# Two places for the modulated input, statistics spread over steps, and a stacked last feed-forward chunk in a two-layer transformer kernel

**Trace summary.** One profiled execution on the slowest core, in us unless ns is written; L12 is line 12 of the kernel. 1 busy time (PEld: TensorE's weight loads), 2 busy tenths in 40 slices (PEclk: granted clock), 3 DMA queues, 4 the chain that ended last, 5 costly groups with the idle time before them and its releaser, 6 DMA issues.

```text
span 1389.4 us, 30555 instructions
## 1 busy us (share of the span) xinstructions
PE 1287.2 (93%) x10052; PEld 1226.4 (88%) x10052; DVE 1068.2 (77%) x2558; ACT 788.3 (57%) x2574; POOL 420.1 (30%) x325
## 2 busy tenths in 40 slices
PE   5999999999999999999799978889999988999997
PEld 5989999999999999999689978888888877999997
DVE  5778878798888879788655659999999974666665
ACT  4555555555555555555534459888999972333333
POOL 3433416051332506143244430333221233111211
PEclk9999999999999999999999989999999998999999
DMA  6410101000000100002232154534434400001001
GB/s 229 152 56 2 36 0 34 0 15 19 15 19 0 35 0 15 19 15 80 84 91 68 56 157 130 152 115 145 121 113 113 144 16 23 24 24 44 23 23 38
DMA packets 49324, 84.99 MB, mean 61 GB/s; under 512 B 4832, under 2 KB 23824, under 8 KB 49232
## 3 DMA queue, kind: packets, MB, share of 16 engines
q1 hardware_dynamic: 43648, 62.41, 15.0%
q0 software_dynamic: 5488, 22.01, 5.1%
q10 hardware_dynamic: 144, 0.02, 0.0%
HBM read 56.89 MB, written 30.15 MB: 63 GB/s over the span
## 4 chain that ended last, share of the span: by engine, by line
PE 53%; DVE 19%; ACT 12%; issue 9%; DMA 2%; POOL 2%; SPq 1%; DVEq 0%; ACTq 0%; POOLq 0%
PE bank L1375 45%; ACT pt_f L803 3%; ACT work L803 3%; PE bank L1473 3%; DVE nmax L1182 3%; ACT bank L725 2%; DVE work L1054 1%; DVE nmax L1029 1%; ACT raw L812 1%; DVE h L960 1%; DVE pt L1064 1%; DMA stack_rows<-qk 1%; DMA v<-stack_rows 1%; ACT h_f L685 1%; PE bank L1389 1%
## 5 line engine op out<-in xcount | busy, mean ns | idle before, releaser
L1375 PE MATMUL bank<-h,W 128*128 128x256 f32 x3336 | 463.5, 289 | 19.1 <-DVE h L960 16.3
L1375 PEld LDWEIGHTS bank<-h,W 128*128 128x128 f32 x3336 | 423.0, 194 | 23.5 <-issue 18.2
L521 POOL TENSOR_TENSOR raw<-raw 128x660 f32<-128x660 f32 x105 | 173.7, 1654 | 278.0 <-DVE raw L1047 274.2
L720 ACT ACTIVATE ot<-bank 128x256 fp32r<-128x256 f32 x128 | 49.3, 385 | 202.3 <-PE bank L1375 202.3
L1182 DVE TENSOR_REDUCE nmax<-bank 128x2 f32<-128x256 f32 (+1 forms) x256 | 129.4, 548 | 10.8 <-PE bank L1575 10.8
L725 ACT ACTIVATE bank<-bank,nmax 128x256 f32<-128x256 f32 x256 | 114.2, 446 | 35.6 <-DVE nmax L1029 35.0
L476 POOL TENSOR_TENSOR rstd<-ve,mhalf 128x2 f32<-128x2 f32 x33 | 23.7, 717 | 350.4 <-DVE ve L936 350.4
L1375 PE MATMUL bank<-qk 128*128 128x256 f32 x768 | 114.9, 285 | 14.2 <-DVE work L1054 14.1
L1375 PE MATMUL bank<-pt,W 128*128 128x256 f32 x816 | 119.8, 285 | 2.2 <-DVE pt L1310 1.6
L1375 PE MATMUL bank<-W,h 128*128 128x512 f32 (+1 forms) x468 | 120.9, 379 | 0.6 <-DVE W L986 0.6
L803 ACT ACTIVATE work<-bank,nmax 128x128 f32<-128x128 f32 (+1 forms) x256 | 106.8, 464 | 20.3 <-DVE nmax L1182 20.1
(11 more groups left out here) (184 smaller groups left out, 2789.4 us busy)
## 6 DMA issues: line engine op xcount, KB each, us to landing
stack_rows<-qk SPq DMA_DIRECT2D x64, 256.0 KB, 3.0
W<-stack_rows SPq DMA_DIRECT2D x16, 512.0 KB, 4.2
spare<-x_steps POOLq DMA_DIRECT2D x25, 256.0 KB, 3.1
raw<-wqkv SPq DMA_DIRECT2D x12, 512.0 KB, 4.9
x_steps<-xn SPq DMA_DIRECT2D x24, 256.0 KB, 2.1
x_cur<-x_steps SPq DMA_DIRECT2D x24, 256.0 KB, 2.8
v<-stack_rows SPq DMA_DIRECT2D x32, 128.0 KB, 4.4
W<-stack_rows SPq DMA_DIRECT2D x32, 128.0 KB, 4.5
```

Source lines behind the costliest of these rows:

```text
L521: nc.gpsimd.tensor_tensor(decoded, decoded, entries(j), ALU.add).then_inc(pchain, 1)
L720: nc.scalar.activation(ot[:, n % 4, 0, :], bank[4][:, 0:T], ACT.Copy).then_inc(o_hi, 1)
L1375: ins = nc.tensor.matmul(ps, w(j, wp), m(j, mp), start=(first and j == 0 and a == 0), stop=(last and j == n - 1 and a == 2), **kw)
```

**Starting point.**

- time, median of 3 runs: 1392.92 us (1391.98 to 1394.82)
- profiled execution: its time / its span: 1390.95 us / 1389.4 us
- granted TensorE clock, mean: 0.984
- TensorE (PE) busy: 1287.2 us, 93%
- VectorE (DVE) busy: 1068.2 us, 77%
- ScalarE (ACT) busy: 788.3 us, 57%
- GpSimd (POOL) busy: 420.1 us, 30%
- chain that ended last, by engine: PE 53%, DVE 19%, ACT 12%, issue 9%

**Reference program.**

```python
h = _layernorm(x) * (1 + ca) + sa          # modulated input
x = x + ga * attn0(h)                      # 16 heads of 128, softmax
h = _layernorm(x) * (1 + cb) + sb
x = x + gb * ffn0(h)                       # 256 -> 688 -> 256, weights lut[idx], silu(gate) * up
# second layer, with its own modulation
h = _layernorm(x) * (1 + ca) + sa
x = x + ga * attn1(h)                      # 16 differential causal heads of 8 (two softmaxes)
h = _layernorm(x) * (1 + cb) + sb
x = x + gb * experts(h)                    # 8 experts of 176, top 2
```

**Change tried.**

- h gets a second place, used in turn by even and odd batches in attention 0, feed-forward 0 and experts. The second is `h_work`, laid over the upper half of `work` (attention 0, feed-forward 0), or part of `v` (experts). The loops over batches have two batches in their body. `prep_low` no longer waits for the last readers, and comes at head step 13 instead of 15 and at expert chunk 7 instead of 10; in feed-forward 0 it stays at the last chunk.
- In attention 0 the statistics of the next batch stand at steps 9 and 10 and the normalisation at 11, instead of 12 and 13; the transposes at step 12 instead of 14, the scale and shift at 13 instead of 15.
- In attention 0 `x_cur` is loaded by DMA, and `x_next` by a second DMA; the copy between them is gone.
- The modulation table is made in four parts in steps 10, 11, 12 and 14 of the first batch, instead of all in step 10.
- The last feed-forward chunk has 688 - 640 = 48 real columns. Gate and up now stand in one block of 128 weight columns (gate at 0, up at 64), with one product group instead of two; element-wise work of that chunk is on 48 partitions. The decoded weights shrink from 4608 to 4352 columns.
- Piece 3 of the decoded weights, which passes through `work`, is loaded only after the last QK product of attention 0. On GpSimd the power for the next batch comes before a wait for a DMA.

```diff
+LAST = INTER - (FK - 1) * P
+UP_AT = 64
-FLAT_B = 2 * CC * FP + FK * C
+FLAT_B = CC * FP + CC * (FP - P) + FK * C
...
+        with nc.sbuf_tensor("work_low", [P, 1024], F32), nc.sbuf_tensor("h_work", [P, 2, CC, T], F32R) as h_work:
+            pass
...
+        h_sides = (h, h_work)
+        h_expert = (h, v[:, 0, 0].rearrange("p t (a n) -> p t a n", a=2))
...
+        def up_ps(k):
+
+            return bank[k % 4][UP_AT:UP_AT + LAST, 0:T] if k == FK - 1 else bank[k % 4][:, T:2 * T]
...
-            with sp.Fori(0, B) as s:
-                exchange(s, x_steps[s + B], x_next, 2)
+            with sp.Fori(0, B - 1) as s:
+                exchange(s, x_steps[s + B], ahead=True)
...
+                rstd_stage(b + 1)
                 pool.wait_ge(dec_out, b * 16)
                 pool.sem_inc(dec_out_1, 1)
-                rstd_stage(b + 1)
...
+                if n == 3:
+                    pool.wait_ge(qk_full, at(qk_full, B - 1, H0 - 1))
...
             def finish(s, late=False):
                 dve.wait_ge(yt_full, at(yt_full, s))
+                dve.wait_ge(x_load, at(x_load, s - 1, 15))
...
-                    add.then_inc(dcom2, 1)
-                    dve.wait_ge(dcom2, at(dcom2, s))
-                    nc.vector.tensor_copy(x_cur[:, :, :], x_next[:, :, :]).then_inc(x_moved, 1)
...
-                if cur and i == H0 - 1:
-                    prep_low(b + 1)
...
-                if cur and i == 12:
...
-                    prep_stats(b + 1, x_next)
+                if cur and i == 9:
...
+                    modulation(b + 1)
+                    moments_of(b + 1, x_next, 0)
+                if cur and i == 10:
+                    moments_of(b + 1, x_next, 1)
+                    moments_end(b + 1)
+                if cur and i == 11:
+                    prep_apply(b + 1, x_next)
                 if cur and i == 13:
-                    prep_apply(b + 1, x_next)
+                    prep_low(b + 1, dst=coming)
...
-                if i == 10:
-                    table()
-            with dve.Fori(1, B) as b:
-                for i in range(H0):
-                    head_step(b, i)
+                if i in (10, 11, 12, 14):
+                    table((10, 11, 12, 14).index(i))
+            with dve.Fori(1, B - 1, 2) as b:
+                for side in (1, 0):
+                    for i in range(H0):
+                        head_step(b + 1 - side, i, coming=h_sides[1 - side])
...
                 if k == FK - 1 and cur and not final:
-                    prep_low(b + B + 1, free=(gu_full, b, FK - 1))
+                    prep_low(b + B + 1, dst=coming)
...
-                if k == EK - 1 and cur:
-                    prep_low(b + 3 * B + 1, free=(eg_full, b, EK - 1))
+                if k == 7 and cur:
+                    prep_low(b + 3 * B + 1, dst=coming)
...
-                    for x, w in enumerate((WG, WU)):
+                    for x, w in enumerate((WG, WU)[:2 if k < FK - 1 else 1]):
                         last = three(bank[k % 4][:, x * T:(x + 1) * T],
                                      lambda j, a: w[:, a, j, k * P:(k + 1) * P], lambda j, a: h[:, a, j, :], CC)
```

More of the change, by code:

```diff
@@ L159, in program @@
         WG = WB[:, :, 0:CC * FP].rearrange("p l (c n) -> p l c n", c=CC)
-        WU = WB[:, :, CC * FP:2 * CC * FP].rearrange("p l (c n) -> p l c n", c=CC)
-        WD = WB[:, :, 2 * CC * FP:FLAT_B].rearrange("p l (k n) -> p l k n", k=FK)
+        WU = WB[:, :, CC * FP:CC * (2 * FP - P)].rearrange("p l (c n) -> p l c n", c=CC)
+        WD = WB[:, :, CC * (2 * FP - P):FLAT_B].rearrange("p l (k n) -> p l k n", k=FK)
         C0 = 2 * FLAT_B
@@ L197, in program, with valid @@
         guf = work[:, 512:1024].rearrange("p (s n) -> p s n", s=2)
+        def valid(k):
+            return slice(0, LAST if k == FK - 1 else P)
+        def up_ps(k):
+            return bank[k % 4][UP_AT:UP_AT + LAST, 0:T] if k == FK - 1 else bank[k % 4][:, T:2 * T]
         def gated(k):
@@ L235, in program @@
         x_load = sem("x_load", 16, 16)
+        x_ahead = sem("x_ahead", 16)
         x_store = sem("x_store", 16, 16)
@@ L379, in _, with exchange @@
             sp.wait_ge(x_copy, 32)
-            def exchange(s, dst, place=x_cur, ahead_by=1):
+            def exchange(s, dst, ahead=False):
                 sp.wait_ge(x_moved, at(x_moved, s))
@@ L385, in exchange @@
                 sp.dma_start(dst, x_out[:, :, :]).then_inc(x_store, 16)
-                sp.dma_start(place[:, :, :], x_steps[s + ahead_by]).then_inc(x_load, 16)
+                sp.dma_start(x_cur[:, :, :], x_steps[s + 1]).then_inc(x_load, 16)
+                if ahead:
+                    sp.dma_start(x_next[:, :, :], x_steps[s + 2]).then_inc(x_ahead, 16)
             def stored(s):
@@ L427, in stack @@
                                  q_rows[half, 32 * i:32 * i + 32]).then_inc(stack_in[half], 16)
-            with sp.Fori(0, B) as s:
-                exchange(s, x_steps[s + B], x_next, 2)
+            with sp.Fori(0, B - 1) as s:
+                exchange(s, x_steps[s + B], ahead=True)
                 stored(s)
-            with sp.Fori(B, 2 * B - 2) as s:
+            with sp.Fori(B - 1, 2 * B - 2) as s:
                 exchange(s, x_steps[s + B])
@@ L713, in head_step @@
                                          ).then_inc(qk_hi, 1)
-                if cur and i == H0 - 1:
+                if cur and i == 13:
                     prep(b + 1)
@@ L781, in chunk @@
                     act.wait_ge(down_done, at(down_done, b, last_user(n % FK, 4, FK) - (n < 0) * FK))
-                    nc.scalar.activation(gu_slot(n % FK, 0), guf[:, n % 2, :], ACT.Copy).then_inc(gu_hi, 1)
+                    rows = valid(n % FK)
+                    nc.scalar.activation(gu_slot(n % FK, 0)[rows], guf[rows, n % 2, :], ACT.Copy).then_inc(gu_hi, 1)
             for k in range(FK):
@@ L892, in shifts, with table @@
                 link(nc.vector.tensor_scalar(mod[:, 0:B, 2:4], mod[:, 0:B, 2:4], 1.0, None, ALU.add))
[L894 to L901, removed]
+            def table(part):
@@ L902, in table @@
                 scale = mod[:, B:STEPS, 2:4]
-                link(nc.vector.tensor_scalar(scale, scale, 1.0, None, ALU.add))
-                gt = work[:, 1024:1024 + 2 * STEPS].rearrange("p (s k) -> p s k", k=2)
+                gt = sign[:, :].rearrange("p (s k) -> p s k", k=2)
                 ga = mod[:, 0:STEPS, 4:6]
-                link(nc.vector.tensor_scalar(gt, ga, 0.0, 2.0, ALU.is_ge, ALU.mult))
-                link(nc.vector.tensor_scalar(gt, gt, -1.0, None, ALU.add))
-                link(nc.vector.tensor_tensor(ga, ga, gt, ALU.mult))
@@ L909, in table @@
-                link(nc.vector.tensor_scalar(ga, ga, 0.25, None, ALU.max))
-                link(nc.vector.tensor_tensor(ga, ga, gt, ALU.mult))
+                if part == 0:
+                    dve.wait_ge(mod_ps, len(mods))
+                    src = tr_ps[:, 0:192].rearrange("p (l k b) -> p l b k", l=2, k=12)
+                    nc.vector.tensor_copy(mod[:, 0:B, 4:6], src[:, 0, :, 4:6])
+                    nc.vector.tensor_copy(mod[:, B:2 * B, :], src[:, 0, :, 6:12])
+                    nc.vector.tensor_copy(mod[:, 2 * B:3 * B, :], src[:, 1, :, 0:6])
+                    link(nc.vector.tensor_copy(mod[:, 3 * B:4 * B, :], src[:, 1, :, 6:12]))
@@ new lines, in table @@
+                if part == 1:
+                    link(nc.vector.tensor_scalar(scale, scale, 1.0, None, ALU.add))
+                    link(nc.vector.tensor_scalar(gt, ga, 0.0, 2.0, ALU.is_ge, ALU.mult))
+                if part == 2:
+                    link(nc.vector.tensor_scalar(gt, gt, -1.0, None, ALU.add))
+                    link(nc.vector.tensor_tensor(ga, ga, gt, ALU.mult))
+                if part == 3:
+                    link(nc.vector.tensor_scalar(ga, ga, 0.25, None, ALU.max))
+                    link(nc.vector.tensor_tensor(ga, ga, gt, ALU.mult))
@@ L920, in moments, with moments_of, moments_end @@
             def moments(s, x):
-                n = [0]
-                def step_link(ins):
-                    n[0] += 1
+                for t in range(TT):
+                    moments_of(s, x, t)
+                moments_end(s)
+            def moments_of(s, x, t):
+                ins = nc.vector.bn_stats(stats[:, t, :], x[:, t, :])
+                if t == TT - 1:
                     ins.then_inc(dcom, 1)
[L927 to L931, removed]
+            def moments_end(s):
+                dve.wait_ge(dcom, s * 2 + 1)
                 dve.sem_inc(carrier, 1)
@@ L934, in moments, with apply_to @@
                     last = nc.vector.bn_aggr(mv[:, t, :], stats[:, t, :])
-                step_link(last)
+                last.then_inc(dcom, 1)
+                dve.wait_ge(dcom, s * 2 + 2)
                 nc.vector.tensor_scalar(ve[:, :], mv[:, :, 1], EPS, None, ALU.add).then_inc(var_ok, 1)
             def prep_apply(s, x, xn=xn):
[L940 to L943, removed]
                 for t in range(TT):
```

(97 more changed lines are left out.)

13 lines of the change are left out of this document (7 added, 6 removed).

**Predicted.** TensorE was taken to bound the kernel nearly everywhere, busy 1287.2 of 1389.4 us. Gains of 11 + 7 + 6 + 1 = 25 us from 1392.9 gave 1368 us, range 1360 to 1378 us.

**Effect.** New time over old: 0.9839, so faster.

The changed kernel takes 1370.34 us (median of 4 runs, 1368.27 to 1374.01) against 1393.05 us of the kernel before in the same comparison, 22.7 us less; the ratio is 0.9839, with a 95% interval of 0.9815 to 0.9862. The profiled execution has a span of 1369.2 us at a mean granted clock of 0.981.

A forecast was written before the change was run, and what follows sets the result against it.

The forecast's parts named there:

- waits for h: TensorE's waits for the next modulated input h, 13.3 us in 20 waits: second place and earlier copy save 11 us.
- the copy of x: First attention stage: VectorE's 1.43 us copy of x_next into x_cur goes, saving 7 us over seven batches.
- the stacked chunk: Last feed-forward chunk: 6 matmuls fewer in each of 8 batches, 6.7 us at 0.139 us each; 6 us taken.
- the first batch's table: First batch's modulation table, spread over four steps instead of one, cuts part of the 3.8 us softmax-product wait: 1 us.
- The way to the other side: TensorE gets a lower clock in late stages, or VectorE's moved work opens new waits: 30 us lost, 1398 us; slower 0.02.

**Why the prediction was right in size, and which of its steps were wrong.**

The forecast was 1368 us with a range of 1360 to 1378, as a sum of four gains: 11 us from waits for h, 7 from the copy of x, 6 from the stacked chunk, 1 from the first batch's table. Measured were 1370.34 us, 22.7 us less than before. That the total came so near is in part luck: the gain from h came out larger (9.7 and 6.3 us in two stages, where 11 were forecast for three), the stacked chunk gave 0.8 of 6 us, and a loss that was not in the sum took 6.5 us.

- **The main cause.** VectorE work no longer stands in front of TensorE's at the change of batch, in attention 0 and in the experts. Each part was put back alone: a single place and a late copy of h in the expert stage cost 9.7 us (1380.03 us), the copy of x in attention 0 6.7 us (1377.03 us), the late preparation of h there 6.3 us (1376.6 us). That these three make just 22.7 us is chance: each is uncertain by 3 to 4 us, about 2 us of the 9.7 are hardly due to that edit, the loss of 6.5 us below has to come off, and gains without a run of their own come on top (0.45 us in each batch of attention 0, 1.4 us ahead of its first residual addition, 1.3 us in feed-forward 0).
- **The copy of x, 7 us:** held, 6.7 us. It took 1.43 us beside a GpSimd operation, 0.45 us in the one place where GpSimd computed nothing; about 0.8 us of it reached the end in each batch.
- **"With a second place and an earlier copy nearly all [of the 13.3 us of waits for h] should go; I take 11 us":** held for the experts (6.0 us of waits gone, a batch 28.10 to 27.04 us) and undersized for attention 0, where the row of the wait for h, 0.27 us a batch, understated it: the instructions that write h also delayed a row maximum behind them on VectorE, and moving the preparation was worth 1.15 us a batch. The step failed in feed-forward 0, where the waits grew from 5.3 to 7.8 us in six batches. The prediction put these waits down to the last matmuls that read h. But in both kernels VectorE's cast of h ended 0.28 to 0.29 us behind the end of a GpSimd subtraction (it takes 1.50 us beside it and 0.42 us without it), so the second place couldn't bring h forward; and with fewer matmuls ahead TensorE waited longer for it.
- **The stacked last chunk, 6 us:** this step failed; it counted TensorE's busy time as time. With the six matmuls run again in every batch the kernel took 1368.93 us and the period of a batch stayed at 15.3 us (15.30 before, 15.25 after); only the last batch lost 0.8 us. The busy time removed became a wait for h. With GpSimd's splitting of weights held back until h was written, the cast took 0.42 us and the period fell to 14.0 us, which shows that the overlap with GpSimd held it; that kernel as a whole (1370.67 us) lost the gain again, mainly in a late batch.
- **Not in the sum: the loop with two batches in its body.** The prediction put nothing in the sum for the doubled bodies. In attention 0 the two batches with a jump back take 81.1 to 81.2 us instead of 77.4. With TensorE's loop written out the kernel took 1363.85 us, so the jumps cost 6.5 us of the gain.
- **The way to the other side** was a lower granted clock in the late stages or new waits of up to 30 us. The mean granted clock was 0.981 against 0.984. New waits came, but of 6.5 us, and at the jumps of TensorE's loop.
- **The table of the first batch, 1 us:** about right in size, but read from the wrong row. The 3.8 us wait that the prediction names lies at 27 us, before the table is made (79 us); the table's own wait is 1.69 us:

```profile
27.19 1.14 PE L1375 MATMUL bank<-qk 128*128 128x256 f32 x6 [3.77 <-DVE work L1054]
...
85.10 0.95 PE L1375 MATMUL bank<-qk 128*128 128x256 f32 x6 [1.69 <-DVE work L1054]
```

In the changed kernel the latter is 0.83 us. The first residual addition came at 134.95 us instead of 136.35, and between 132.8 and 135.1 us in the other kernels with the table in four parts. The table had no run of its own.

What stays open: the first batch of attention 1, from the last addition of feed-forward 0, took 85.4 us before and 88.5 us after. Over the eight profiled executions it took 85.3 to 86.2 us where TensorE's longest wait there for a DMA of stacked rows was at most 2.5 us, and 87.8 to 88.8 us where it was 2.8 to 3.6 us. The granted clock doesn't sort them so: it was 0.88 in the changed kernel, but also 0.88 in the one with TensorE's loop written out (86.2 us), and 0.92 in that with the expert stage put back (87.8 us). Why that DMA was late in some was not tried, nor whether it changes from execution to execution of one kernel.

**What to carry to other kernels.**

Before counting removed matmuls as time, look at what releases the next batch: if it is a chain on other engines, the busy time turns into a wait. Compare VectorE copies and casts at their shortest and at their typical duration: here they differed threefold (0.45 and 1.43 us, 0.42 and 1.50 us), and each long one lay beside a GpSimd operation. Moving that operation shortened a batch by 1.3 us, but it delayed another batch, so look at where its work goes. A loop body that is doubled in order to alternate buffers should be checked for a new gap at the jump, by the period of each batch and not by the mean.

**What the runs showed that was not expected.**

- A jump back of a loop with two batches of attention 0 in its body cost 2.5 to 2.7 us of TensorE's time and 3.7 us of the batch; in the profiles of the other kernels with this loop, 1.2 to 5.1 us of the batch. With one batch in its body all these periods were 79.80 us.
- A 128x512 float32 cast on VectorE took 1.50 us instead of 0.42 in each of the six batches of feed-forward 0 in which it was issued just behind a GpSimd subtraction of 1.3 us, and ended 0.28 us after it.
- A wait row names only the last release: in attention 0 the waits for h were 1.9 us before, but putting the preparation of h back to its late steps cost 6.3 us, with waits for h of 1.3 us.
